# Segment sums of a graph network: one register load per pair, and the gather wait on ScalarE

**Trace summary.** How to read it: one execution, slowest core, us unless ns; L and a number is a source line. 1 busy time by engine, 2 the same in 40 slices (tenths; PEclk the granted TensorE clock), 3 DMA queues, 4 the chain that set the end, 5 groups by cost and what they waited for, 6 DMA issues and landing times. The chain is left out here.

```text
span 3545.4 us, 67144 instructions
## 1 busy us (share of the span) xinstructions
PE 2335.3 (66%) x7794; PEld 1530.2 (43%) x7795; DVE 1732.2 (49%) x4767; ACT 827.4 (23%) x3031; POOL 2056.7 (58%) x2127
## 2 busy tenths in 40 slices
PE   3898655555566999960455565699555555559980
PEld 1454333333364666640333343344333333356650
DVE  8778555555452222215455555432555555643338
ACT  1344333333220222210122222111222222112220
POOL 3777477777476777765677777100777777004430
PEclk9999877777766999985777867899777778559995
DMA  1100234433112111102544434100333333022223
GB/s 53 38 2 2 67 126 127 147 124 124 55 39 79 32 33 33 32 24 77 164 124 127 124 113 124 30 18 18 106 113 102 101 114 101 26 106 64 63 56 109
DMA packets 133071, 276.12 MB, mean 78 GB/s; under 512 B 47505, under 2 KB 77819, under 8 KB 129542
## 3 DMA queue, kind: packets, MB, share of 16 engines
q0 software_dynamic: 91360, 195.35, 18.9%
q1 hardware_dynamic: 34918, 73.22, 5.9%
q10 hardware_dynamic: 6720, 6.77, 0.6%
HBM read 238.12 MB, written 37.08 MB: 78 GB/s over the span
## 5 line engine op out<-in xcount | busy, mean ns | idle before, releaser
L631 POOL DMA_INDIRECT seg_table_G<-table,wbuf x1248 | 1183.5, 948 | 751.6 <-DMA wbuf<-records 288.4
L727 PE MATMUL bank<-seg_table_G,seg_table_hot 128*128 x2640 | 982.4, 537 | 882.8 <-SPq L617 430.5
L727 PEld LDWEIGHTS bank<-seg_table_G,seg_table_hot 128*128 128x128 f32 x2640 | 650.5, 266 | 1214.8 <-issue 1068.5
L672 DVE TENSOR_TENSOR wbuf<-wbuf,bank 128x256 f32 (+1 forms) x1320 | 557.9, 423 | 311.1 <-PE bank L727 282.9
L709 ACT ACTIVATE seg_table_wl<-wbuf,minus 128x1 f32 x1320 | 375.1, 294 | 917.6 <-DVE seg_table_hot L665 544.9
L197 POOL DMA_INDIRECT records<-rec,pos_dst x416 | 405.7, 975 | 126.9 <-issue 126.9
L665 DVE TENSOR_SCALAR seg_table_hot<-iota_row,seg_table_wl 128x128 f32<-128x128 f32 x880 | 266.7, 304 | 336.6 <-issue 247.2
L1101 ACT ACTIVATE ff_hT<-bank,ff_b 128x128 f32<-128x128 f32 x704 | 194.5, 377 | 641.7 <-PE bank L1060 641.7
L1068 PE MATMUL bank<-wbuf,ff_hT 128*128 x1408 | 324.6, 380 | 7.3 <-ACT ff_hT L1101 3.5
L1050 PE MATMUL bank<-wbuf,ff_xT 128*128 x704 | 327.6, 601 | 1.9 <-DVE ff_xT L1114 0.7
L356 PE MATMUL bank<-wbuf 128*128 128x416 f32 x800 | 291.6, 525 | 51.9 <-ACT wbuf L322 50.6
(11 more groups left out here) (233 smaller groups left out, 1844.7 us busy)
## 6 DMA issues: line engine op xcount, KB each, us to landing
seg_table_G<-table,wbuf POOLq DMA_INDIRECT x1248
wbuf<-in_m_w SPq DMA_DIRECT2D x8, 2048.0 KB
wbuf<-in_m_w SPq DMA_DIRECT2D x16, 1024.0 KB
slots_y<-ff_y SPq DMA_DIRECT2D x56, 128.0 KB
records<-rec,pos_dst POOLq DMA_INDIRECT x416, 2.1
table<-wbuf SPq DMA_DIRECT2D x2, 3200.0 KB
tokens_x<-wbuf ACTq DMA_DIRECT2D x10, 640.0 KB
cb_Y<-tokens_y SPq DMA_DIRECT2D x5, 1280.0 KB, 6.4
```

The lines of the kernel that those rows point to most:

```text
L631: pool.indirect_dma_start(G[:, a:a + D], None, table[:, :], bass.IndirectOffsetOnAxis(recs[:, t + 1, 0:1].bitcast(i32), 0))\
L672: dve.tensor_tensor(a, a, banks[b][:, 0:WIDE], ALU.add).then_inc(s_acc, 1)
L727: pe.matmul(banks[b][:, 0:WIDE], hot[:, b, :], G[:, ds(at[j], WIDE)], start=True, stop=True)\
```

**Starting point.**

| what | value |
|---|---|
| median of 3 runs | 3548.63 us |
| the profiled execution | 3547.2 us, its span 3545.4 us |
| granted TensorE clock, mean | 0.81 |
| busy share | PE 66%, GpSimd 58%, VectorE 49%, ScalarE 23% |
| gathers of the sums (L631) | 1248, 948 ns each |
| matmuls of the sums (L727) | 2640 records for 1320 pairs |
| adds of the sums (L672) | 1320, 423 ns each |
| one-hots (L665 / L662) | 880 of 304 ns / 440 of 364 ns |

**Computes.**

```python
# layer 0
messages = edge_val[:, None] * x[edge_col]
agg = segment_sum(messages, edge_row, num_segments=3125)
# layer 1, twice (input rows, then hidden rows)
msg = x[src]
agg = segment_sum(msg, dst, num_segments=3125)
```

**Change tried.** A loop turn now holds 40 pairs instead of 8. Each engine loads one value for one pair; VectorE and TensorE issue the load for the next pair ahead of using it. ScalarE waits for `s_done`, and TensorE no longer does. In the last two sums ScalarE copies the destination and VectorE compares it with the column number plus 128 times the block, so ScalarE loads no block there. VectorE adds a bank four pairs behind the one-hot and loads no separate offset: the offset is computed in registers from the block. GpSimd waits for `s_seg` at every fourth tile.

```diff
-                        at_least(pool, s_seg, t - DEEP + NB)
+                        if t % 4 == 0:
+                            at_least(pool, s_seg, t + 3 - DEEP + NB)
...
+                def value(eng, row, pair, lo, hi):
+                    return eng.value_load(m[row, ds(pair, 1)], min_val=lo, max_val=hi)
...
# VectorE
-                            dve.tensor_scalar(hot[:, b, :], iota_row[:, 0:P], wl[:, b, 1:2], None,
-                                              ALU.is_equal).then_inc(s_hot, 1)
+                            dve.tensor_scalar(hot[:, b, :], iota_row[:, 0:P], plus[:, ds(blk, 1)], wl[:, b, 1:2],
+                                              ALU.add, ALU.is_equal).then_inc(s_hot, 1)
...
+                    def turn(t):
+                        base = t * LONG
+                        first = isinstance(t, int) and t == 0
+                        blk = {}
+                        for i in range(-LAG, 0):
                             if not first:
-                                add(t - 1, b + UN // 2, at[b])
...
+                                blk[i] = value(dve, BLOCK, base + i, 0, NB)
+                        blk[0] = value(dve, BLOCK, base, 0, NB)
+                        for i in range(LONG):
+                            one_hot(base + i, i % UN, blk[i])
+                            if i + 1 < LONG:
+                                blk[i + 1] = value(dve, BLOCK, base + (i + 1), 0, NB)
+                            if i >= LAG or not first:
+                                add(base + (i - LAG), (i - LAG) % UN, blk.pop(i - LAG))
...
# ScalarE
+                        for i in range(LONG):
+                            b = i % UN
+                            tile = value(act, GATHERS, base + i, 1, EC)
+                            r = recs[:, ds(tile, 1), :].rearrange("p a f -> p (a f)")
+                            at_least(act, s_hot, base + (i - UN + 1))
+                            act.wait_ge(s_done, tile)
+                            if which == 0:
+                                act.copy(wl[:, b, 0:1], r[:, 1:2])
+                                blk = value(act, BLOCK, base + i, 0, NB)
                                 act.activation(wl[:, b, 1:2], r[:, 2:3], ACT.Identity,
-                                               bias=minus[:, ds(blk[j], 1)]).then_inc(s_wl, 1)
...
+                            else:
+                                act.copy(wl[:, b, 1:2], r[:, 2:3]).then_inc(s_wl, 1)
...
# TensorE
-                                pe.wait_ge(s_done, tile[j])
...
+                        at = value(pe, DEEP_AT, base, 0, (DEEP - 1) * AW)
+                        for i in range(LONG):
+                            b = i % UN
+                            pe.wait_ge(s_hot, base + (i + 1))
+                            at_least(pe, s_acc, base + (i - UN + 1))
+                            pe.matmul(banks[b][:, 0:WIDE], hot[:, b, :], G[:, ds(at, WIDE)],
+                                      start=True, stop=True).then_inc(s_seg, 1)
+                            if i + 1 < LONG:
+                                at = value(pe, DEEP_AT, base + (i + 1), 0, (DEEP - 1) * AW)
```

More of the change, by code:

```diff
@@ L28 @@
 DEEP = 32
+LONG = 40
+LAG = 4
 GB = 16
@@ L120, in gnn_moe_program @@
         minus = sb(top, "minus", [P, NB + 1])
+        plus = sb(top, "plus", [P, NB + 1])
         iota_col = sb(top, "iota_col", [P, 1])
@@ L125, in gnn_moe_program @@
         edge_map = [sb(top, f"edge_map{i}", [P, PAIRS], i32) for i in range(2)]
-        ACC_AT, BLOCK, GATHERS, DEEP_AT = (slice(32 * i, 32 * i + 1) for i in range(4))
+        BLOCK, GATHERS, DEEP_AT = (slice(32 * i, 32 * i + 1) for i in range(1, 4))
         exp_map = [sb(top, f"exp_map{i}", [1, m["NT"]], i32) for i, m in enumerate(MOE)]
@@ L379, in _ @@
                 dve.tensor_scalar(minus[:, :], tmpi[:, 0, 0:NB + 1], -float(P), None, ALU.mult)
+                dve.tensor_scalar(plus[:, :], tmpi[:, 0, 0:NB + 1], float(P), None, ALU.mult)
                 ch.link(dve.tensor_copy(iota_col[:, :], part_i[:, :]))
@@ L438, in pair_maps @@
                         dve.wait_ge(s_map, n)
-                        dve.tensor_scalar(m[ACC_AT, :], banks[4][ACC_AT, 0:PAIRS], float(AW), None, ALU.mult)
                         dve.tensor_copy(m[BLOCK, :], banks[4][BLOCK, 0:PAIRS])
@@ L599, in segment_sum, with turns @@
                 block = ctx.enter_context(nc.Block())
[L601 to L604, removed]
+                assert PAIRS % LONG == 0 and LONG % UN == 0
+                def value(eng, row, pair, lo, hi):
+                    return eng.value_load(m[row, ds(pair, 1)], min_val=lo, max_val=hi)
+                def turns(eng, turn):
+                    turn(0)
+                    with eng.Fori(1, PAIRS // LONG) as t:
+                        turn(t)
                 @block.sync
@@ L656, in _, with one_hot @@
                         dve.memset(acc, 0.0).then_inc(s_zero, 1)
-                    def one_hot(t, b):
-                        dve.wait_ge(s_wl, t * UN + (b + 1))
-                        at_least(dve, s_seg, (t - 1) * UN + (b + 1))
+                    def one_hot(j, b, blk):
+                        dve.wait_ge(s_wl, j + 1)
+                        at_least(dve, s_seg, j - UN + 1)
                         if which == 0:
@@ L664, in one_hot @@
                         else:
-                            dve.tensor_scalar(hot[:, b, :], iota_row[:, 0:P], wl[:, b, 1:2], None,
-                                              ALU.is_equal).then_inc(s_hot, 1)
[L668 to L671, removed]
-                        dve.tensor_tensor(a, a, banks[b][:, 0:WIDE], ALU.add).then_inc(s_acc, 1)
@@ L674, in turn @@
[L674 to L678, removed]
-                            if not first:
-                                add(t - 1, b + UN // 2, at[b])
[L681 to L693, removed]
+                            dve.tensor_scalar(hot[:, b, :], iota_row[:, 0:P], plus[:, ds(blk, 1)], wl[:, b, 1:2],
+                                              ALU.add, ALU.is_equal).then_inc(s_hot, 1)
@@ new lines, in add @@
+                    def add(j, b, blk):
+                        if isinstance(j, int) and j == 0:
+                            dve.wait_ge(s_zero, 1 + counted)
+                        dve.wait_ge(s_seg, j + 1)
+                        at_least(dve, s_acc, j)
+                        a = acc[:, ds(blk * AW, WIDE)]
+                        dve.tensor_tensor(a, a, banks[b][:, 0:WIDE], ALU.add).then_inc(s_acc, 1)
+                    def turn(t):
[3 more added lines that the diff above has]
+                        for i in range(-LAG, 0):
+                            if not first:
+                                blk[i] = value(dve, BLOCK, base + i, 0, NB)
[6 more added lines that the diff above has]
+                                add(base + (i - LAG), (i - LAG) % UN, blk.pop(i - LAG))
@@ L695, in _ @@
+                    turns(dve, turn)
+                    for i in range(PAIRS - LAG, PAIRS):
+                        add(i, i % UN, value(dve, BLOCK, i, 0, NB))
                 @block.scalar
@@ L699, in turn @@
                     def turn(t):
[L700 to L708, removed]
+                        base = t * LONG
+                        for i in range(LONG):
[7 more added lines that the diff above has]
+                                blk = value(act, BLOCK, base + i, 0, NB)
                                 act.activation(wl[:, b, 1:2], r[:, 2:3], ACT.Identity,
-                                               bias=minus[:, ds(blk[j], 1)]).then_inc(s_wl, 1)
-                    turn(0)
-                    with act.Fori(1, PAIRS // UN) as t:
-                        turn(t)
+                                               bias=minus[:, ds(blk, 1)]).then_inc(s_wl, 1)
+                            else:
+                                act.copy(wl[:, b, 1:2], r[:, 2:3]).then_inc(s_wl, 1)
+                    turns(act, turn)
                 @block.tensor
@@ L718, in turn @@
                     def turn(t):
[L719 to L725, removed]
-                                pe.wait_ge(s_done, tile[j])
-                                pe.matmul(banks[b][:, 0:WIDE], hot[:, b, :], G[:, ds(at[j], WIDE)],
-                                          start=True, stop=True)\
-                                    .then_inc(s_seg, 1)
+                        base = t * LONG
+                        at = value(pe, DEEP_AT, base, 0, (DEEP - 1) * AW)
[7 more added lines that the diff above has]
+                                at = value(pe, DEEP_AT, base + (i + 1), 0, (DEEP - 1) * AW)
                     if counted:
@@ L734, in _ @@
                         pe.wait_ge(s_ready, 2)
-                    turn(0)
-                    with pe.Fori(1, PAIRS // UN) as t:
-                        turn(t)
+                    turns(pe, turn)
         def load_experts(m, w, first, last):
```

**Outcome.** Run time went up by 11.6%.

The changed kernel takes 3958.01 us, the median of 4 runs (3956.68 to 3960.17), against 3548.33 us before: a ratio of 1.1157 (95% interval 1.1143 to 1.117), 410 us slower. The range of the forecast ended at 3920 us.

What follows compares the result with a forecast made beforehand. It took the compute engines' cost per pair, slightly above the gather's pace, to bound the three sums: 3549 + 160 (first sum) + 2 x 50 (last two), about 3805 us; predicted 3800 us, 80% between 3560 and 3920.

Steps and rivals of the forecast that it cites:

- The pairs, not the gather, bound the sums, so what a pair pays decides: Three segment sums: GpSimd's gathers need about 520 us, the third sum takes 576, so per-pair compute work sets the end.
- In the first sum ScalarE pays 0.45 us for each of two loads, 1.6 us per pair, 160 us in all: First sum, ScalarE: two loads, copy, activation and arithmetic make 1.6 us per pair, 715 us against about 555.
- VectorE's load begins only when the engine has drained, so nothing of it hides, and a pair takes 1.4 us: VectorE, last two sums: unhidden load and checks cost 0.52 us per pair instead of about 0.35 to 0.4; 616 us per sum.
- About 50 us more in each of the last two sums: Second and third sums: VectorE at 1.4 us per pair gives 616 us, about 50 us more in each.
- TensorE's loads hide under its matmuls: TensorE in the sums: its register loads run hidden under the matmuls; no time was added for them.
- The gather wait on ScalarE costs little: Sums: moving the wait for the gather to ScalarE costs little; no time was added for it.
- The strongest way to the other side, single loads that run beside the datapath: Sums: loads issued ahead overlap, pairs drop below the gather's 1.25 us, kernel takes about 3460 us; chance of faster 0.2.

**Why the prediction was wrong.**

The main cause of the 410 us is ScalarE in the first of the three sums: two register loads of one value each per pair, where the kernel before made two loads for four pairs. Each holds up the operation behind it, and a pair took 1.96 us; the sum of the kernel before ran at 1.29 us per pair. With those loads batched by four again and all else of the change kept, the kernel took 3652.8 instead of 3958.0 us, and the first sum 580 instead of 887. What is left, 103 us over the kernel before, lies mostly in the loop turns of the other two sums. TensorE's clock, granted at 0.50 in the first sum, was at 0.75 again in that run; in the other two sums a pair took 1.22 to 1.23 us at either level of the clock.

The forecast was 3549 + 160 + 2 x 50, which makes 3809 and was put at about 3805 us. Its steps came out so:

- *The pairs, not the gather, bound the sums, so what a pair pays decides.* Right. With ScalarE's loads batched by four and the loop written out, the sums end at 525 to 527 us, at the gather's 520, and the kernel takes 3416.7 us. Writing the loop out also takes the address arithmetic around each load away, so the two causes are not separated there.
- *In the first sum ScalarE pays 0.45 us for each of two loads, 1.6 us per pair, 160 us in all.* This term was mis-sized, and it is the step that put the time outside the range. The engine was right, and so was that each pair pays for two loads. But the price of a load, 279 ns, was taken from the expert stage; in the first sum it was 453 ns. The trace of the kernel before had a nearer row: ScalarE's load of four values in that sum took 484 ns. Twice 0.17 is the 0.35 us between 1.6 and 1.96 us per pair, over 440 pairs about 155 us; the sum grew by 318 instead of 160. That the rest of the term fitted was luck: each load starts while the copy or the activation ahead of it still runs (at 702.24 the copy had 0.10 us left, at 703.17 the activation 0.20), so 0.3 us per pair is hidden that the forecast summed, and arithmetic and the spaces between instructions take about 0.53 us, by subtraction, where it had 0.25. The sum before was also 569 us (398 to 967), not about 555, and ScalarE's nine jumps of about 2.5 us, 22 us together, were not counted.
- *VectorE's load begins only when the engine has drained, so nothing of it hides, and a pair takes 1.4 us.* Wrong. In the changed kernel the load starts at 3108.8, with the one-hot at 3108.77, and in the kernel before it starts at 3028.6, beside the add that runs from 3028.51 to 3028.93. The idle gap of 1.33 us in the kernel before looked longer than the load and its checks only because these were summed from durations without the spaces between the instructions: the last assert comes 1.5 us after the load starts, where the forecast summed 1.2. The register stream is what VectorE waits for, and a pair takes 1.24 us, less than before.
- *About 50 us more in each of the last two sums.* The measured 50 and 44 us agree, but for another reason. The pace of a pair got better; the loss is nine jumps per sum with 6.4 to 7.2 us of idle VectorE each, which the forecast did not count. At the one read closely, VectorE's instructions stood for 2.8 us behind the jump, and five loads in a row took about 3.8 us more. With turns of 8 pairs the same jump took 0.3 us and the instruction queue moved 53 packets instead of 323, so most of the 2.8 us is, as far as these runs show, code fetched again. The Trainium skill, "Runtime: NRT & Kernel Launch", section "Instruction fetch mechanics", says that a taken branch to code outside the fetched window must wait for a DMA of it; these two runs agree, at 2.8 against 0.3 us.
- *TensorE's loads hide under its matmuls.* Wrong as a rule. With a second load per pair, for the gather wait moved back to TensorE, the gap between its weight loads grew from 0.72 to 1.34 us, the third sum from 613 to 810 us, and the kernel took 4321 us instead of 3958. With its one load TensorE kept VectorE's pace of 1.22 to 1.24 us, so the miss cost nothing that the runs show.
- *The gather wait on ScalarE costs little.* Borne out as far as the runs go: with the wait back on TensorE the first sum was 25 us shorter, of the 318 that it had grown. No run moved the wait alone, as TensorE then loads a second value per pair.
- *The strongest way to the other side, single loads that run beside the datapath.* The overlap is real on VectorE, but an operation behind the load still waits for it in the same stream: the add comes 0.55 us after the one-hot has ended, although the load ran beside the one-hot. This way came true only once ScalarE loaded by four and the loop was written out: VectorE's pair in the last sums went down to 1.06 us, below the gather's pace, and the kernel took 3416.7 us where this way had put 3460.

**What to carry to other kernels.**

Count an engine's instruction stream like its datapath: a load of one value costs nearly what a load of four does, and whatever stands behind it in order waits, so batch the values, or make the addresses constant, before moving a load ahead. Price a register load from the stage in which it will run: on ScalarE the same load cost 453 ns in one stage and 277 in another. Before lengthening a loop's body, look at the instruction queue's packets and at the gap behind the branch.

**What the runs showed of the hardware.**

- A register load of one value on ScalarE took 453 ns in the first sum and 277 ns in the third, in both behind a 0.19 us copy. Why is open. It is not the wait for the gather (453 ns with that wait on TensorE) and not the loop (451 ns with the loop written out).
- One value cost 303 ns on VectorE and four 343 ns. The Trainium skill, "Runtime: NRT & Kernel Launch", section "Instruction fetch mechanics", gives about 200 ns per register even in bulk, for loads that its section "Terms" says come from HBM; these loads from SBUF do not scale so, and the measurement decides here.
- Written out without a loop, 440 pairs per engine moved 213 packets on the instruction queue where the loop of 40 pairs moved 323, kept VectorE idle for at most 3.1 us at a time in the third sum (6.7 with the loop), and ended the last two sums at the gather's pace, 525 us.
- A jump of the loop of 40 pairs cost ScalarE 2.4 us in the second sum and 0.25 us in the third, in bodies of the same length, and TensorE about 0.3 us in every sum. What sets these apart no run shows.
- How much of a 40-pair turn would be left without the four reloads was not tried.
